# Eight-core mixed-layer kernel: where the wide attention transposes its softmax shares, its order of maxima and turns, and its places for projections

## The diff under test

`shares` loses its 16 slots in `fills`: the four transposes now follow the last `weigh` step of their group and go into columns 128 to 255 of the value banks 4 to 7, and ScalarE copies them right ahead of `keep_raw`. The projections of the next pair come behind units 5, 9 and 13 instead of 4, 7 and 13, and TensorE starts one directly behind the unit's scores. For the unit behind a projection, VectorE does the `turn` of the unit ahead of it before its `greatest`, not after it. The first pair's `spread_values`, and the wait for the value copy, leave the opening block and are issued by SyncE at the start of the block with the units.

```diff
--- before.py
+++ after.py
@@ -1480,9 +1480,8 @@
     HALVES = 2
     STEPS = 4
     LAG = 1
-    SHARED_AT = 2
     KINDS = ("queries", "keys", "values")
-    MADE_AT = {4: 0, 7: 1, 13: 2}
+    MADE_AT = {5: 0, 9: 1, 13: 2}
     QUANTISE = {PAIRS * PER // ffn.SLICES * g + 4 * n + 6: (g, n) for g in range(ffn.SLICES) for n in (*Quantiser.SCALE, *Quantiser.ROUND)}
     SIGN = {PAIRS * PER // ffn.SLICES * g + 4 * Quantiser.SCALE[-1] + 8: g for g in range(ffn.SLICES)}
 
@@ -1497,9 +1496,6 @@
         e, n = divmod(u, PER)
         if n in MADE_AT and e + 1 < PAIRS:
             fills.append(("make", len(KINDS) * e + MADE_AT[n]))
-        if u % GROUP == SHARED_AT and u >= GROUP:
-            fills.append(("shares", u // GROUP - 1))
-    fills.append(("shares", GROUPS - 1))
     place = {fill: i for i, fill in enumerate(fills)}
 
     def banks(fill):
@@ -1515,7 +1511,7 @@
         ot = ffn.heads
         S = {n: k.sem(k.ctx, "l2a_" + n) for n in (
             "q", "k", "v", "qc", "kc", "vc", "swapped_0", "swapped_1", "spread_0", "spread_1", "third", "loaded_0", "loaded_1", "gelu", "mm", "s",
-            "made", "kept", "scores", "top", "exp", "turned", "pv", "recip", "wide", "shared", "share", "raw", "o")}
+            "made", "kept", "scores", "top", "exp", "turned", "pv", "recip", "wide", "share", "raw", "o")}
         with ExitStack() as actx:
             p = (k.s, k.g)
             pt = k.sb(actx, "l2a_pt", [P, 2, 2, KB, GT, 32])
@@ -1573,10 +1569,8 @@
                     ffn.load(sp)
                     sp.wait_ge(S["qc"], 1)
                     swap(sp, bufs[0], S["swapped_0"])
-                    for done in ("vc", "k"):
-                        sp.wait_ge(S[done], 1)
+                    sp.wait_ge(S["k"], 1)
                     given.load_pair(sp, slice(2, 3), 0, S["third"])
-                    spread_values(sp, bufs[0], S["spread_0"])
                     sp.wait_ge(given.loaded, 16 * given.LOADS)
                     sp.wait_ge(S["third"], 16)
                     sp.wait_ge(ffn.S["loaded"], 16)
@@ -1612,6 +1606,7 @@
             with nc.Block() as block:
                 @block.sync
                 def _(sp):
+                    spread_values(sp, bufs[0], S["spread_0"])
                     for e in range(1, PAIRS):
                         first = len(KINDS) * (e - 1)
                         sp.wait_ge(S["kept"], first + 1)
@@ -1634,7 +1629,7 @@
                         if i < 2:
                             return
                         kind, n = fills[i - 2]
-                        pe.wait_ge(S[{"unit": "exp", "make": "kept", "shares": "share"}[kind]], n + 1)
+                        pe.wait_ge(S[{"unit": "exp", "make": "kept"}[kind]], n + 1)
 
                     def scores(u):
                         e, qi, h = unit(u)
@@ -1663,7 +1658,7 @@
 
                     def fill(i):
                         kind, n = fills[i]
-                        {"unit": scores, "make": make, "shares": shares}[kind](n)
+                        {"unit": scores, "make": make}[kind](n)
 
                     def weigh(m, step):
                         e = m * GROUP // PER
@@ -1681,25 +1676,25 @@
                                     ins = pe.matmul(k.bank[DH * h:DH * h + DH, 4 + r, 0:P], b.v[rows, n, DH * h:DH * h + DH],
                                                     pt[rows, m % 2, h, n, :, :].rearrange("p a b -> p (a b)"), start=n == 0, stop=n == KB - 1)
                         if step == STEPS - 1:
-                            ins.then_inc(S["pv"], 1)
+                            shares(m)
 
                     def shares(m):
-                        first = banks(("shares", m)).start
-                        wait_drained(place["shares", m])
                         pe.wait_ge(S["wide"], m + 1)
                         for t in range(GT):
-                            ins = pe.transpose(k.bank[:, first, P * t:P * t + P], wide[:, 2 * t:2 * t + 2, :].rearrange("p a b -> p (a b)"), k.ident[:, :])
-                        ins.then_inc(S["shared"], 1)
+                            ins = pe.transpose(k.bank[:, 4 + t, P:2 * P], wide[:, 2 * t:2 * t + 2, :].rearrange("p a b -> p (a b)"), k.ident[:, :])
+                        ins.then_inc(S["pv"], 1)
 
                     at = 0
                     for u in range(U):
                         while at <= place["unit", min(u + AHEAD, U) - 1]:
                             fill(at)
                             at += 1
+                        if at < len(fills) and fills[at][0] == "make":
+                            fill(at)
+                            at += 1
                         m, step = divmod(u - GROUP - LAG, GROUP)
                         if m >= 0 and step % 2 == 0:
                             weigh(m, step // 2)
-                    fill(at)
                     for step in range(STEPS):
                         weigh(GROUPS - 1, step)
 
@@ -1724,10 +1719,13 @@
                         dve.reciprocal(total[:, m % 2, :], total[:, m % 2, :]).then_inc(S["recip"], 1)
 
                     own = Steps(dve, ffn.qz.S["own"])
+                    ahead = [u for u in range(U) if fills[place["unit", u] - 1][0] == "make"]
                     for u in range(U):
                         greatest(u)
-                        if u:
+                        if u and u not in ahead:
                             turn(u - 1)
+                        if u + 1 in ahead:
+                            turn(u)
                         if u % GROUP == 0 and u:
                             invert(u // GROUP - 1)
                         if u in QUANTISE:
@@ -1749,13 +1747,13 @@
                                        accum_out=total[:, m % 2, i:i + 1]).then_inc(S["exp"], 1)
 
                     def keep_share(m):
-                        act.wait_ge(S["shared"], m + 1)
                         if m:
                             act.wait_ge(S["o"], m)
-                        act.copy(share[:, :, :].rearrange("p a b -> p (a b)"), k.bank[:, banks(("shares", m)).start, :]).then_inc(S["share"], 1)
+                        act.copy(share[:, :, :], k.bank[:, 4:8, P:2 * P]).then_inc(S["share"], 1)
 
                     def keep_raw(m):
                         act.wait_ge(S["pv"], m + 1)
+                        keep_share(m)
                         act.copy(outputs(m), k.bank[:, 4:8, 0:P].rearrange("p r (t q) -> p r t q", q=32)).then_inc(S["raw"], 1)
 
                     def keep(j):
@@ -1771,17 +1769,13 @@
                         if kind == "make":
                             keep(n)
                             continue
-                        if kind == "shares":
-                            if n == GROUPS - 1:
-                                keep_raw(n - 1)
-                            keep_share(n)
-                            continue
                         exponent(n)
                         if n in SIGN:
                             ffn.qz.scalar_sign(act, SIGN[n], ffn.slice(SIGN[n]))
                         if n % GROUP == 0 and n >= 2 * GROUP:
                             keep_raw(n // GROUP - 2)
-                    keep_raw(GROUPS - 1)
+                    for m in (GROUPS - 2, GROUPS - 1):
+                        keep_raw(m)
 
                 @block.gpsimd
                 def _(pool):
@@ -1795,7 +1789,7 @@
                     def spread(m):
                         pool.wait_ge(S["recip"], m + 1)
                         if m:
-                            pool.wait_ge(S["shared"], m)
+                            pool.wait_ge(S["pv"], m)
                         pool.tensor_copy(wide[:, :, :], total[:, m % 2, :].unsqueeze(2).to_broadcast([P, GROUP, DH])).then_inc(S["wide"], 1)
 
                     for m in range(GROUPS):
```

## The program it belongs to

```python
def _L2_attn_ref(X, Wq, Wk, Wv, Wpost):
    Q, K, V = ((X @ W).reshape(n, s, 16, 64) for W in (Wq, Wk, Wv))
    attn = softmax(einsum('bshe,bthe->bsth', Q, K / sqrt(64)), axis=2)
    A = gelu(einsum('bsth,bthe->bshe', attn, V).reshape(n, s, 1024), approximate=False)
    return X + A @ Wpost

x = x + _L2_attn_ref(xn, ...) * silu(_L2_ffn_ref(xn, ...))   # xn = layernorm(x)
```

## The kernel as it stood

| what | number |
| --- | --- |
| median of three runs | 1694.5 us |
| profiled execution, its time / span of the slowest core | 1689.06 us / 1687.3 us |
| spans of the eight cores | 1664.2 to 1687.3 us |
| busy in the span: PE / DVE / ACT / POOL | 81% / 64% / 42% / 14% |
| first / last `greatest` (L1712) starts | 395.3 us / 761.7 us |
| L1712 `greatest` / L1720 `turn`, one, as listed | 1.20 / 1.23 us |
| start of one to start of the next, without a wait | 1.1 to 1.16 us |
| L1748 exponential and the read of its sum | 1.11 + 0.19 us |
| L1397 to L1414, one step of the quantiser | 0.15 to 1.23 us |

### One profiled run, no edit

One profiled execution on the slowest core, in us unless ns is written; L12 is line 12 of the kernel. 1 busy time (PEld: TensorE's weight loads), 2 busy tenths in 40 slices (PEclk: granted clock), 3 DMA queues, 4 the chain that ended last, 5 costly groups with the idle time before them and its releaser, 6 DMA issues. The chain is left out here.

```text
span 1687.3 us, 42235 instructions; the slowest of 8 cores (1664.2 to 1687.3 us)
## 1 busy us (share of the span) xinstructions
PE 1358.5 (81%) x18146; PEld 808.6 (48%) x18146; DVE 1078.4 (64%) x1505; ACT 705.8 (42%) x1231; POOL 243.2 (14%) x216
## 2 busy tenths in 40 slices
PE   7999899664888888886578777879789788788785
PEld 3445389541555555455232642642463464365354
DVE  4824466435888887892847637637657666665663
ACT  4433355313555455542424324325345344354343
POOL 0001203300000100001004204203102201211210
PEclk9989999858999999999879899889899899899888
DMA  8001046113332321223004103103102201301300
GB/s 238 1 1 56 30 127 174 47 39 77 70 70 58 70 58 39 54 54 108 21 6 98 40 24 87 40 13 84 54 14 60 72 2 43 94 2 36 95 2 17
DMA packets 78987, 95.90 MB, mean 57 GB/s; under 512 B 11008, under 2 KB 65040, under 8 KB 77392
## 3 DMA queue, kind: packets, MB, share of 16 engines
q1 hardware_dynamic: 76432, 84.91, 19.0%
q0 software_dynamic: 2368, 8.29, 1.7%
HBM read 48.34 MB, written 5.24 MB: 32 GB/s over the span
## 5 line engine op out<-in xcount | busy, mean ns | idle before, releaser
L1712 DVE TENSOR_REDUCE l2a_top<-banks 128x1 f32<-128x1024 f32 x128 | 153.8, 1202 | 64.4 <-PE banks L1649 57.7
L1649 PE MATMUL banks<-l2a_k,l2a_q 64*128 64x512 f32 x512 | 139.6, 643 | 54.4 <-ACT s_branch L1748 26.9
L1681 PEld LDWEIGHTS banks<-l2a_pt,l2a_v 32*64 32x64 f32 x8192 | 121.0, 131 | 60.5 <-issue 60.5
L1681 PE MATMUL banks<-l2a_pt,l2a_v 32*64 32x128 f32 x8192 | 138.5, 276 | 11.4 <-issue 11.4
L1748 ACT ACTIVATE g_branch<-banks,l2a_top 128x1024 f32<-128x1024 f32 x64 | 71.3, 1115 | 98.5 <-DVE l2a_top L1712 98.5
L1748 ACT ACTIVATE s_branch<-banks,l2a_top 128x1024 f32<-128x1024 f32 x64 | 71.3, 1114 | 76.1 <-DVE l2a_top L1712 76.1
L1649 PEld LDWEIGHTS banks<-l2a_k,l2a_q 64*128 64x128 f32 x512 | 42.4, 188 | 112.8 <-ACT s_branch L1748 49.7
L2644 PE MATMUL banks<-l3f_sh,l3f_wq 128*128 128x448 f32 (+6 forms) x192 | 84.4, 522 | 13.6 <-PEq L2795 6.4
L2633 PE MATMUL banks<-l3f_sq,l3f_heads 128*16 128x448 f32 (+6 forms) x192 | 79.0, 495 | 9.3 <-ACT l3f_sq L2614 9.3
L1935 PE MATMUL banks<-l3a_k,l3a_q 128*128 128x512 f32 x128 | 73.2, 702 | 14.7 <-PEq L2594 14.7
L2691 POOL TENSOR_TENSOR l3f_k<-l3f_k,l3f_part 128x480 f32<-128x480 f32 (+5 forms) x48 | 50.2, 1047 | 237.5 <-DVE l3f_part L2716 237.5
(11 more groups left out here) (430 smaller groups left out, 2819.4 us busy)
## 6 DMA issues: line engine op xcount, KB each, us to landing
l2a_v<-l2a_ot SPq DMA_DIRECT2D x128, 128.0 KB, 3.2
l3f_wq<-in_l3f_wqk SPq DMA_DIRECT2D x7, 1024.0 KB, 4.9
moe_ew<-in_moe_experts SPq DMA_DIRECT2D x16, 386.0 KB, 5.1
l2a_q<-l2a_q SPq DMA_DIRECT2D x16, 256.0 KB, 3.7
l3f_wv<-in_l3f_wv SPq DMA_DIRECT2D x7, 512.0 KB, 5.6
l3f_wo<-in_l3f_wo SPq DMA_DIRECT2D x7, 512.0 KB, 3.7
l3f_rot<-l3f_straight SPq DMA_DIRECT2D x32, 112.0 KB, 2.3
l3f_rot<-l3f_straight SPq DMA_DIRECT2D x32, 104.0 KB, 2.2
```

Of the source, the lines that this page charges most:

```text
L1649: ins = pe.matmul(k.bank[:, first + c, :], b.q[r, h ^ c, P * qi:P * qi + P], b.k[r, h, :], start=True, stop=True)
L1681: ins = pe.matmul(k.bank[DH * h:DH * h + DH, 4 + r, 0:P], b.v[rows, n, DH * h:DH * h + DH], pt[rows, m % 2, h, n, :, :].rearrange("p a b - ...
L1712: dve.tensor_reduce(top[:, u % 4:u % 4 + 1], both(banks(("unit", u))), AX.X, ALU.max, negate=True).then_inc(S["top"], 1)
```

## Forecast, written ahead of the run

VectorE was taken to set the pace of the units, with some 49 us of idle gaps to win. Start 7, projections 9 and shares 7 us, tail even, made 23 us off 1691: 1668 us, range 1655 to 1681.

## Timing with the edit

Change in run time: -1.4%.

The kernel became faster by 1.4%: the ratio of the changed kernel to the one before is 0.9862, 95% interval 0.9831 to 0.9893, which is 23 us off the 1692.7 us of before. The undisturbed executions took 1667.9 and 1668.4 us; the median over all six, 1704.1 us, is no measure, since in the other four one die ran at a lower clock.

The account below looks back on a forecast made before the run.

Parts of the forecast that it names:

- The start: Opening block: without sixteen SyncE transfers it ends when the third weight load lands, near 385.5 instead of 392.3 us; 7 us won.
- The projections: Wide attention units: early turn moves the gap to the second unit behind a projection; idle 37 to 28 us, 9 us won.
- the old gap behind unit 4: Units' stage before the change: a projection behind unit 4 was taken to cost about 2.1 us of VectorE idle time.
- The places: Projections in the units: the quantiser's step now falls into the second unit's gap, taking 0.8 us on average off 2.1 us.
- The shares: Units' stage: 12 us of idle goes with the slots, 0.3 us given back for each of 15 transposes; 7 us won.
- The tail: End of the stage: loses the wait for shares ahead of the last group, gains a copy at its end; about even.
- The feared other side: Units: transposes delay scores on TensorE, ScalarE waits in order before its next exponential; 3 us in 16 groups, giving 1715 us.

## Review

### Why the prediction was right in its sum, and where its terms were off

**The main cause.** The change won about 23 us (ratio 0.986) in two nearly equal parts of the wide attention. The opening block no longer waits for SyncE to issue sixteen transfers: the start fell from 22.6 to 11.5 us, and with only this changed in the old kernel the start took 12.3 us, the units stayed as long and the executions were 10 us shorter. And the 128 units took 359.6 instead of 370.8 us, because VectorE, which sets their pace, idled 36.4 instead of 49.7 us for late scores.

**The start, forecast 7 us: right mechanism, too small.** The forecast let the block end about 4.5 us after SyncE had issued the third weight load; the next block started 2.5 us after that, and 10 to 11 us were won. The transfers beside the first units cost nothing that shows: with the move alone the units took 371.2 us, in the kernel before 370.8 us.

**The projections, forecast 9 us from 37 to 28 us of idle time: right in mechanism and in idle time, less in time.** It was said that the early turn fills the gap ahead of the first unit behind a projection, that the gap then stands ahead of the second unit, held by a weigh step (a quarter of a group's products with the values) and scores on TensorE, and that only the quantiser's step hides some of it. Idle time at these units went from 36.3 to 28.4 us, and moved from the first unit (31.1 to 5.8 us) to the second (5.2 to 22.6 us). Two misses met in that sum: the forecast left nothing ahead of the first unit and 28 us ahead of the second (three times 1.3 us in seven pairs is 27). Its 2.1 us for the old gap behind unit 4 was read in one pair; in four of the seven pairs it was 1.3 us on most cores. With the old order of maxima and turns put back, the gap of 1.32 us ahead of the first unit returned and the units took 5.7 us longer, not the 27 us that 21 gaps of 1.3 us would be. With the weigh step taken out from between the two scores, the second gap closed, and longer ones opened elsewhere. What the sum left out is that VectorE's busy time rose by 2.0 us; with the old order it fell back by 1.8 us.

**The places carry more than the forecast gave them.** It counted them only as letting the quantiser fall into the gap. With projections back behind units 4, 7 and 13 and all else changed, the units took 370.6 us: the 11 us were gone. Behind an even unit the directly started projection and a weigh step stand ahead of the next scores, and VectorE waited 1.6 us there with the projection at TensorE's full clock and 3.3 us where the granted clock was 0.59. Behind unit 7 no step of the quantiser hides the gap at the second unit, 2.3 us each time. The parts of the change are not additive: undoing order, shares and places one by one costs 5.7, 4.2 and 11.0 us in the units, 20.9 us in all, where they won 11.2 us together. With the old places the rest of the change won nothing in the units.

**The shares, forecast 7 us: too large.** The forecast was 12 us of idle time gone with the slots, less 0.3 us for each of 15 groups of transposes. Idle time at the units behind the old slots fell by 10.5 us (12.6 to 2.1), and that at other places, those behind the transposes among them, rose by 5.0 us (0.7 to 5.7). With the shares in slots again the units took 4.2 us longer, 3.7 us on the cores at the higher clock, but the tail was 1.6 us shorter, so by themselves they are worth 2 to 4 us, little more than two executions differ. Two things were missed. A slot behind unit 10 runs together with the wait of the projection behind unit 9 and then costs only its transposes, 0.6 us. And 1.8 us of the idle time that was put down to slots stands ahead of unit 11 of the last pair after the change as well, with neither a slot nor a projection near: on core 7 of the changed kernel TensorE itself idled 1.92 us there, although the exponential that frees its banks had ended before; what held it was not found.

**The tail, forecast even: 0.8 us longer,** 21.5 for 20.7 us. The feared other side, ScalarE held in order behind the transposes, did not come: its copies of shares and outputs ran 1.3 us after the transposes were done, and the next exponential came 0.15 us behind them.

So the forecast of 1668 us was met with a start 4 us better, units about 5 us worse and a tail 1 us worse than its terms. The mechanisms held, but that the sum came out so exactly is luck: these misses nearly cancel.

### What to carry to other kernels

A block of the program ends with its slowest queue: transfers that are issued last and needed late belong at the head of the next block, and in this kernel that was won in full and by itself (10 us for moving one call). Where one engine sets the pace and another is nearly as full, an idle gap of the first can be the second's work seen late; re-ordering the first then moves the gap to the next place at which they meet, and only what it can do in the gap is won. Before a longer wait is put down to the order of work, look at the granted clock of that stretch and of that core. Count such gaps over the whole period, with the slots near each other taken together, and test a new order together with the places that it needs, since the one without the other can win nothing.

### What the runs showed of the hardware

Issuing a transfer kept SyncE busy for 0.71 us (11.30 us for sixteen), and it landed 3.2 us after its issue began. The Trainium skill says in DMA: Bandwidth & Descriptors, section Issuing engines are not separate DMA queues, that the sequencer's time to initiate a transfer is usually small relative to the transfer itself. For one transfer this trace agrees, at about a fifth; but sixteen issues on one engine add up, and in the opening block of the kernel before their 11.3 us were what the start waited for.

The granted clock of TensorE differed between cores of one execution, and the units took longer where it was lower: with the shares in slots, 370.9 and 370.2 us for the units on the two cores at 0.89, against 360.9 to 364.4 us on the six at 0.98 to 0.99.
